# Moving the making of the sign weights into the FFN, with five smaller reorderings, in a fused attention and FFN layer

**Profile.** How to read it: one execution, slowest core, us unless ns; L and a number is a source line. 1 busy time by engine, 2 the same in 40 slices (tenths; PEclk the granted TensorE clock), 3 DMA queues, 4 the chain that set the end, 5 groups by cost and what they waited for, 6 DMA issues and landing times.

```text
span 4070.4 us, 62416 instructions; the slowest of 8 cores (4031.5 to 4070.4 us)
## 1 busy us (share of the span) xinstructions
PE 3828.6 (94%) x22924; PEld 1898.4 (47%) x22924; DVE 1615.9 (40%) x3134; ACT 1424.2 (35%) x2293; POOL 183.8 (5%) x350
## 2 busy tenths in 40 slices
PE   5999999888889999999999999998999999999997
PEld 2444444444444455555555555443444434344433
DVE  4244444654434442122211111235434666634444
ACT  2111111144545433366666666221222212111222
POOL 0000000000000000000000000000000000000110
PEclk8999999998999999999999999999999999999999
DMA  9345655688897734633322233875854535269984
GB/s 233 68 88 109 122 100 124 129 164 172 183 181 161 157 76 78 159 76 76 74 61 59 67 66 102 219 170 150 199 137 162 174 110 175 91 184 245 266 254 166
DMA packets 193257, 568.61 MB, mean 140 GB/s; under 512 B 21696, under 2 KB 99648, under 8 KB 164288
## 3 DMA queue, kind: packets, MB, share of 16 engines
q0 software_dynamic: 49824, 271.93, 35.7%
q1 hardware_dynamic: 116640, 252.82, 19.6%
q10 hardware_dynamic: 26496, 39.86, 3.0%
HBM read 626.72 MB, written 142.61 MB: 189 GB/s over the span
## 4 chain that ended last, share of the span: by engine, by line
PE 78%; DMA 13%; DVE 4%; ACT 3%; issue 2%; SPq 0%; POOL 0%; DVEq 0%; ACTq 0%; POOLq 0%
PE ps L29 76%; DMA qb<-Qs 3%; DMA wfs<-sgo 3%; PE ps L33 2%; DMA o<-out2s 2%; ACT pt L37 1%; DMA x2s<-x 1%; DMA x<-xin 1%; DVE bn L77 1%; DMA ocs<-ocs_in 1%; DMA wsl<-wv 1%; DVE blk_r L53 1%; DVE x L61 1%; DMA yfc<-ys 0%; SPq L89 0%
## 5 line engine op out<-in xcount | busy, mean ns | idle before, releaser
L29 PE MATMUL ps<-wsl,blk_r 128*128 128x512 bf16 x5120 | 1230.1, 384 | 43.4 <-DMA wsl<-wv 19.8
L29 PE MATMUL ps<-blk_r,wsl 128*128 128x512 bf16 x5120 | 1191.1, 383 | 0.2 <-DMA wsl<-wqk 0.2
L37 ACT ACTIVATE pt<-ps,qmx 128x512 bf16<-128x512 f32 (+3 forms) x1280 | 762.7, 622 | 678.4 <-PE ps L29 669.1
L29 PEld LDWEIGHTS ps<-wsl,blk_r 128*128 128x128 bf16 x5120 | 481.3, 99 | 538.8 <-issue 78.0
L29 PEld LDWEIGHTS ps<-blk_r,wsl 128*128 128x128 bf16 x5120 | 484.9, 98 | 528.8 <-issue 21.0
L29 PE MATMUL ps<-qb,k_sb 128*128 128x512 bf16 (+3 forms) x1280 | 438.6, 348 | 73.9 <-ACT pt L37 37.3
L29 PE MATMUL ps<-wsg,blk_kv 128*128 128x512 fp8e4 x2048 | 460.9, 380 | 0.0
L29 PE MATMUL ps<-wsg,blk_r 128*128 128x512 fp8e4 x2048 | 450.0, 380 | 0.0
L53 DVE TENSOR_TENSOR pt<-pt,tri 128x128 bf16<-128x128 bf16 x512 | 113.9, 225 | 803.7 <-ACT pt L37 798.1
L29 PE MATMUL ps<-v_sb,pt 128*128 128x129 bf16 x4352 | 411.4, 221 | 0.0
L29 PEld LDWEIGHTS ps<-v_sb,pt 128*128 128x128 bf16 x4352 | 318.5, 98 | 131.7 <-issue 1.0
(11 more groups left out here) (93 smaller groups left out, 1999.6 us busy)
## 6 DMA issues: line engine op xcount, KB each, us to landing
wsl<-wqk POOLq DMA_DIRECT2D x80, 1024.0 KB, 11.6
x<-xin SPq DMA_DIRECT2D x128, 512.0 KB, 9.2
wsl<-wout POOLq DMA_DIRECT2D x64, 1024.0 KB, 9.4
wsg<-wfs POOLq DMA_DIRECT2D x96, 512.0 KB, 6.2
sgw<-wffn POOLq DMA_DIRECT2D x32, 1024.0 KB, 19.5
x2s<-x SPq DMA_DIRECT2D x64, 512.0 KB, 4.2
wsl<-wv POOLq DMA_DIRECT2D x16, 1024.0 KB, 10.3
qb<-Qs SPq DMA_DIRECT2D x128, 128.0 KB, 3.6
```

The lines of the kernel that those rows point to most:

```text
L29: return lambda e: e.matmul(out, lhsT, rhs, start=start, stop=stop)
L37: return lambda e: e.activation(out, in_, func, bias=bias, scale=scale)
```

**Starting point.**

- time, median of 3: 4061.54 us
- the profiled execution's own time: 4072.01 us
- its span, slowest core (core 6): 4070.4 us (cores 4031.5 to 4070.4)
- TensorE (PE) busy: 3828.6 us, 94%
- VectorE (DVE) / ScalarE (ACT) busy: 1615.9 / 1424.2 us
- chain that ended last: PE 78%, DMA 13%, DVE 4%, ACT 3%
- signs on ScalarE, 128x1024 each: 128 of 1048 ns, 134.2 us, from 835 to 1400 us
- load of a chunk to be signed (`sgw<-wffn`): 32, landing in 9.3 / 19.5 / 28.2 us (min, median, max)
- load of a chunk of `wout`, 2570 to 3100 us: landing in 13.6 us (median)

**Computes.**

```python
def attn(x, w_in, w_out):               # 32 query heads, 8 key/value heads, head size 128
    qkv = einsum('bse,fe->bsf', x, w_in)
    ...                                 # split; rotary embedding on q and k
    scores = einsum('bqhgd,bkhd->bhgqk', qg, k) * scale
    probs = softmax(where(causal, scores, -1e30))
    out = einsum('bhgqk,bkhd->bqhgd', probs, v).reshape(B, S, E)
    return einsum('bse,fe->bsf', out, w_out)

def ffn(x, weight, bias, gate_w, in_channel_scale, out_channel_scale):
    routing = softmax(x @ gate_w.T)     # 8 experts
    in_scale, out_scale = routing @ in_channel_scale, routing @ out_channel_scale
    return x * in_scale @ sign(weight).T * out_scale + bias

x = x + layernorm(attn(layernorm(x), w_in, w_out))
x = x + layernorm(ffn(layernorm(x), weight, ...))
```

**Modification.** The side `signs` goes. Its work is done in the FFN of blocks 0 and 1: as soon as a chunk of signs has been used for the last time in a group of 512 output columns, its buffer gets the signs of the next group's chunk (`sg_make`, 4 steps later), from which TensorE reads at once; a copy is stored to `wfs` for the FFN of blocks 2 and 3. The weights to be signed have two buffers in place of three, in the room of two slots of the bf16 weights. Besides: the first projection turns (transposes) the next tile ahead of the last quarter of the present one, and each quarter waits for its own eviction only; queries have six buffers and are asked for five heads ahead; the store of a head's result is put three items later; the out-scales are cast once to device memory and then loaded through ScalarE's queue; the first half's output projection is evicted by VectorE; the norms of keys and queries are turned some steps later; the in-scale yields 3 steps' worth for 2, and the norms beside the last projections start later.

```diff
-            xt_tile[t] = xt_ready[tb]
+            xt_tile[t, c] = [ev]
...
     def w_next(g, c, free):
-        if g >= F_FIRST:
+        if g >= F_FIRST + 8:
             if g + 2 < len(groups):
                 w_load(g + 2, c, free)
+        elif g >= F_FIRST:
+            s8_free[c] = free
+            n = (g - F_FIRST) * 4 + c + 4
+            if n < 32:
+                at(step[0] + 4, lambda: sg_make(n))
+            else:
+                w_load(F_FIRST + 9, c, free + s8_kept[c])
         elif g == F_FIRST - 1:
-            q = 2 * slot(g, c)
-            for n in (q, q + 1):
-                w_load(F_FIRST + n // 4, n % 4, free)
+            if slot(g, c) >= 2:
+                sg_load(slot(g, c) - 2, free)
+            else:
+                for d in (2 * slot(g, c), 2 * slot(g, c) + 1):
+                    s8_free[d] = free
+                    at(step[0] + (2 if d == 0 else 8 if d == 1 else 10 if d == 2 else 17), lambda d=d: sg_make(d))
...
-    def signs():
...
+    def sg_load(n, free):
+        sg_in[n] = load("gpsimd", sgw[n % 2][:, :], wffn[n // 4, n % 4], f"sgw{n % 2}", free)
+
+    def sg_make(n):
+        c = n % 4
+        a = None
+        for q in range(4):
+            cs = slice(q * 1024, (q + 1) * 1024)
+            a = act(f_sign8(wsg[c][:, cs], sgw[n % 2][:, cs]), [sg_in[n]] + s8_free[c] + s8_kept[c])
+        w_tok[F_FIRST + n // 4, c] = a
+        sg_made[n % 2] = a
+        if n + 2 < 32:
+            sg_load(n + 2, [a])
+        else:
+            for d in (2 * (n % 2), 2 * (n % 2) + 1):
+                w_load(F_FIRST + 8, d, [a])
+        t = load("scalar", wfs[n // 4, c], wsg[c][:, :].bitcast(BF16), f"sgo{c}", [a])
+        sg_tok[n // 4, c] = t
+        s8_kept[c] = [t]
...
-        ev = act(f_acopy(bufs[n][:, :], b.f), [tk] + o2_free.get((k, n), []))
+        w = [tk] + o2_free.get((k, n), [])
+        if tb < 2:
+            ev = dve(f_vcopy(bufs[n][:, :], b.f), w)
+        else:
+            ev = act(f_acopy(bufs[n][:, :], b.f), w)
...
-            n = k % 4
+            n = k % len(qb)
...
-                q_load(k + 3)
+                q_load(k + 5)
...
+            todo.setdefault(cur[0] + 3, []).append(lambda: stored(tb, h, n, ev))
...
+        cst["o"] = load("gpsimd", ocb[:, :, :], ocs_in[:, :, :], "co")
...
-                yield 2
+                yield 3
...
-        yield 26
+        yield 36
...
-        ocs_tok[n] = load("gpsimd", ocs[n][:, :], ocs_in[groups[g][1]], f"co{n}", ocs_free[n])
+        ocs_tok[n] = load("scalar", ocs[n][:, :], ocb[groups[g][1]], f"co{n}", [cst["o"]] + ocs_free[n])
...
-    def next_tile(t):
...
+    def next_tile(t, c):
+        if c == 0:
+            if t + 3 < 8:
+                ln1_load(t + 3)
+            if t == 2:
+                for d in range(2):
+                    w_load(1, d, [])
+        if c == 3 and t + 1 < 8:
+            run(ln1_back(t + 1, "aaaa"))
+            if t + 2 < 8:
+                run(ln1_front(t + 2))
...
-        Side("signs", signs(), 802, 1262, 33),
-        Side("att0", attention(0, 64), 802, 1512, att_total((0, 1))),
+        Side("att0", attention(0, 64), 806, 1512, att_total((0, 1))),
...
-    at(786, turned_norms)
-    at(790, lambda: (spread_norms(0), bound(0), bound(1)))
+    at(794, turned_norms)
+    at(799, lambda: (spread_norms(0), bound(0), bound(1)))
```

More of the change, by code:

```diff
@@ L221, in build_program @@
     ys = scr("ys", [1024, E], BF16)
+    ocb = scr("ocb", [8, 128, 512], BF16)
     wfs = scr("wfs", [8, 4, 128, 2048], BF16)
@@ L245, in build_program @@
     wsg = [al(f"wsg{i}", [128, 4096], FP8, offset=W0 + i * 4 * K) for i in range(8)]
-    sgw = [al(f"sgw{i}", [128, 4096], BF16, offset=K1 + i * 8 * K) for i in range(3)]
-    sgo = [al(f"sgo{i}", [128, 4096], FP8, offset=K1 + (24 + 4 * i) * K) for i in range(2)]
+    sgw = [al(f"sgw{i}", [128, 4096], BF16, offset=W0 + (16 + 8 * i) * K) for i in range(2)]
     x1 = [al(f"x1_{i}", [128, E], F32, offset=o) for i, o in enumerate((K1, R2, K0))]
     xl1 = [al(f"xl1_{i}", [128, E], BF16, offset=V1 + i * 8 * K) for i in range(2)]
-    qb = [al(f"qb{i}", [128, 512], BF16, offset=R1 + i * K) for i in range(4)]
+    qb = [al(f"qb{i}", [128, 512], BF16, offset=R1 + n * K) for i, n in enumerate((0, 1, 2, 3, 16, 17))]
     pt = [al(f"pt{i}", [128, 512], BF16, offset=R1 + (4 + i) * K) for i in range(10)]
@@ L258, in build_program @@
     qsu = [al(f"qsu{i}", [128, 512], BF16, offset=R1 + (18 + i) * K) for i in range(6)]
-    rec = [al(f"rec{i}", [128, 4], F32, offset=R1 + (16 + i) * K) for i in range(2)]
+    rec = [al(f"rec{i}", [128, 4], F32, offset=R1 + 31 * K + 544 + 32 * i) for i in range(2)]
     ast = [al(f"ast{i}", [128, 512], BF16, offset=R1 + (24 + i) * K) for i in range(3)]
@@ L443, in slot, with eight @@
         return [[0, 1, 2, 3], [4, 5, 0, 1]][g][c] if g < 2 else (c + 2) % 4
+    def eight(g):
+        return 0 if g < F_FIRST + 8 else (g - F_FIRST + 1) % 2
     def chunk(g, c):
@@ L447, in chunk @@
             return wsl[slot(g, c)]
-        return wsg[(g - F_FIRST) % 2 * 4 + c]
+        return wsg[eight(g) * 4 + c]
     w_tok = {}
@@ L461, in w_load @@
             i = groups[g][1]
-            w_tok[g, c] = load("gpsimd", chunk(g, c)[:, :].bitcast(BF16), wfs[i, c], f"ws{(g - F_FIRST) % 2 * 4 + c}",
+            w_tok[g, c] = load("gpsimd", chunk(g, c)[:, :].bitcast(BF16), wfs[i, c], f"ws{eight(g) * 4 + c}",
                                free + [sg_tok[i, c]])
     def w_next(g, c, free):
-        if g >= F_FIRST:
+        if g >= F_FIRST + 8:
             if g + 2 < len(groups):
                 w_load(g + 2, c, free)
-        elif g == F_FIRST - 1:
-            q = 2 * slot(g, c)
-            for n in (q, q + 1):
-                w_load(F_FIRST + n // 4, n % 4, free)
+        elif g >= F_FIRST:
[5 more added lines that the diff above has]
+                w_load(F_FIRST + 9, c, free + s8_kept[c])
+        elif g == F_FIRST - 1:
+            if slot(g, c) >= 2:
[4 more added lines that the diff above has]
+                    at(step[0] + (2 if d == 0 else 8 if d == 1 else 10 if d == 2 else 17), lambda d=d: sg_make(d))
         else:
@@ L482, in build_program @@
     sg_tok = {}
-    def signs():
[L485 to L508, removed]
+    sg_in = {}
+    sg_made = [None, None]
+    s8_free = [[] for _ in range(4)]
+    s8_kept = [[] for _ in range(4)]
+    def sg_load(n, free):
[16 more added lines that the diff above has]
+        s8_kept[c] = [t]
     k_ready = {0: [], 1: []}
@@ L632, in pass_c @@
             b = bs[j]
-            if c == 0 and before:
-                before(tb * 4 + j)
+            if before:
+                before(tb * 4 + j, c)
             if kind == "f" and c == 0 and j == 0 and tb != 1 and g + 1 < len(groups):
@@ L645, in pass_c @@
                 if q == 0:
-                    w = [w_tok[g, c]] + (xt_tile[tb * 4 + j] if kind == "v" else a_tok[kind, tb][c])
+                    w = [w_tok[g, c]] + (xt_tile[tb * 4 + j, c] if kind == "v" else a_tok[kind, tb][c])
                     if c == 0:
@@ L731, in attention @@
         if lo == 0:
-            for k in range(3):
+            for k in range(5):
                 q_load(k)
@@ L741, in attention @@
         norm = {}
+        cur = [0]
         def scores(it):
             k, tb, h, kc, j = it
-            qn = k % 4
+            qn = k % len(qb)
             if kc == 0:
-                q_load(k + 3)
+                q_load(k + 5)
             c0 = j * 128
@@ L811, in turned, with stored @@
             b.free = [ev]
+            todo.setdefault(cur[0] + 3, []).append(lambda: stored(tb, h, n, ev))
+        def stored(tb, h, n, ev):
             st = load("sync", As[tb, :, h * 512:(h + 1) * 512], ast[n][:, :], f"as{n}", [ev])
@@ L823, in attention @@
         while n < len(items) or todo:
+            cur[0] = n
             if n < len(items):
@@ L976, in ln23_side @@
     def ln23_side(tbs):
+        ln23_o(tbs[0] * 4)
         ln23_x(tbs[0] * 4)
-        ln23_o(tbs[0] * 4)
-        yield 26
+        yield 36
         for tb in tbs:
@@ L1158, in build_program @@
     run(ln1_front(0))
-    def next_tile(t):
[L1162 to L1169, removed]
+    run(ln1_back(0, "aaaa"))
+    run(ln1_front(1))
+    def next_tile(t, c):
[9 more added lines that the diff above has]
+                run(ln1_front(t + 2))
     def first_over():
@@ L1199, in ln1_b4 @@
         kv_over[1] = p.now("sT", "sV")
+        ones_in(1)
     LN1 = 10
@@ L1205, in build_program @@
         Side("ln1e", ln1_b4(), 738, 798, 4 * 4 + 2 * 6 + 4),
-        Side("signs", signs(), 802, 1262, 33),
-        Side("att0", attention(0, 64), 802, 1512, att_total((0, 1))),
+        Side("att0", attention(0, 64), 806, 1512, att_total((0, 1))),
         Side("att1", attention(64, 128), 1538, 2040, att_total((2, 3))),
-        Side("ln23a", ln23_side((0, 1)), 2058, 2540, 26 + 8 * T23 + 64),
-        Side("ln23b", ln23_side((2, 3)), 2568, 3050, 26 + 8 * T23 + 64),
```

(11 more changed lines are left out.)

**Predicted.** TensorE was taken to bound the kernel, losing nearly everything to waiting and the clock that falls with it. The sum was 4061 - 80 - 20 - 8 + 10 = about 3963 us, range 3915 to 4015.

**Effect.** The edit cost 1.2% of the run time.

The changed kernel takes 4096.16 us (median of 3 runs, 4094.88 to 4128.53) for 4061.54 us before: ratio 1.0119, with a 95% interval of 1.0088 to 1.015 (the two medians alone differ by 34.6 us, 0.9%). It is slower by 1.2%, where 2.4% less had been forecast, and lies outside the range. The profiled execution took 4094.88 us, its slowest core (core 4) 4093.3 us.

What follows compares the result with a forecast made beforehand.

Steps and rivals of the forecast that it cites:

- The step that failed: FFN of blocks 0 and 1: sign loads landing in about 14 us block ScalarE some 3 us per group; 10 to 20 us charged.
- The DMA share: FFN taking the signs in: its share of 0.39 rises by about 0.4, still under the load of the signs' present stage.
- The attention of half 1: Where signs were made, 800 to 1400 us: signs out, more query buffers and later norm steps give 75 to 85 us back.
- The start and the scales: Start without waits for each tile's evictions, scales without GpSimd's queue: waits of 18 and 9 us, 20 counted together.
- VectorE's eviction of the first output projection: Second attention half: VectorE's eviction relieves ScalarE, perhaps 8 us won.
- The wider spacing of the in-scales: FFN: the in-scales' wider spacing gives some 5 us back against the charge there.
- The strongest way to end slower: FFN transfers saturate, loads land in 28 us, ScalarE's queue stops in all eight groups; about 130 us lost for 100 won, 4095 us.

**Why the prediction was wrong.**

**The forecast** was 3963 us: 80 us won in the attention of half 1, 20 at the start and the end, 8 in the first output projection, and 10 lost in the FFN. The kernel took 4096 us for 4062 (medians), with a ratio over its runs of 1.0119.

**The main cause** is the price of the FFN. Making the signs there lengthened that stage by 90 us (494 to 584) and the way into it by 12, and gave all the gain back. With 30 of the 32 cast loads of 1 MB taken away, and everything else left, 64 + 16 = 80 of these 102 us came back and the kernel took 3991 us for 4070 before the change. With three quarters of ScalarE's sign work taken away for 28 of the 32 chunks, nothing did (598 us). So 80 us are the loads'; ScalarE's 125 us gave nothing back while the loads were there, and TensorE's waits in the changed kernel's FFN name no sign.

**The step that failed** is the one that charged 10 to 20 us for the FFN: it priced these loads by their own landing, as some 3 us per group in which ScalarE stands at a sign. That part was about right: they landed in 13.1 us in the median (14 had been assumed), and ScalarE waited 11.2 us for them in the whole stage (5 to 22 on the eight cores). What was left out is what they do to the transfers that were there already. A store of 128 KB of results, which landed in 2.2 us in the median and 8.7 at most before, took up to 28.3 us; the three buffers of results ran out (more were not tried), and VectorE waited 48.7 us for them, where it had not waited before, and 38.4 us for the norms' input (19.1 before). VectorE works in order, so the statistics of the norms came late; ScalarE works in order, so the evictions of the out-scales behind the norms' step came late; TensorE waited 33.1 us for those (1.1 before) and 20.7 us for the norms, in all 92 us for 22, and its granted clock over this stage, 1.00 before the change, was 0.91, with 19 us more of busy time. With the stores of results left out the stage was 25 us shorter, and the loads of the norms took over as what VectorE waits for. In the longest of TensorE's waits (18 us) such a load landed even later than the store that held VectorE. So both kinds of late transfer hold the stage, and what each costs alone is not shown. The Trainium skill states in "DMA: Bandwidth & Descriptors" (section "Issuing engines are not separate DMA queues") that transfers issued by different engines run on the same 16 DMA engines and interleave. By that rule a cast on GpSimd's queue can delay a store on another, and the traces agree: the stores landed after up to 28.3 us beside the casts, and after 8.1 us at most with 30 of the 32 taken away.

**The DMA share misled.** It was 0.39 before and 0.66 after in the same 100 us, and the estimate was that this stays under the load of the old place of the signs (0.82). It does; by the rows the difference is in what waits. Beside the attention the waits were for small query loads, and could be seen before the change; in the FFN the norms have one buffer for their input and the results have three, and late landings there become waits of VectorE.

**The attention of half 1** was right: 910 to 826 us, 84 for the 75 to 85 forecast. TensorE's waits there for queries (28.4 us) are gone, and those for exponentials fell from 25.0 to 0.6 us. What part of it is owed to the six query buffers and the later stores was not tried apart from the signs.

**The start and the scales** were right in kind and size: at full clock the first exponential comes at 800 us for 821, and with the order of the first projection put back alone it comes at 815 to 823; the last stage is 3 us shorter, with no wait for scales. But in the profiled execution six of the eight cores were granted a clock of 0.81 from about 89 to 249 us and reached that point at 829 us. These 29 us compare with the 34.6 us by which the median is above the old one. In the run with the median time two cores took 4085 and 4095 us at a mean clock of 0.97, and the other six 4057 to 4070 us. The low clock isn't shown to belong to the change, nor to be independent of it: with the order of the start put back it showed on four cores, in an execution in which it lasted to past 700 us, and the profiles of five other kernels with the new order showed it on none; but each of the three runs of the changed kernel has two cores or more at a mean clock of 0.962 to 0.973, and the unchanged kernel has such cores (0.973 and 0.974) in one of its nine runs on another chip. The kernel that differs from the changed one by an earlier cast of the scales alone (some 5 us), profiled without the low clock, has a ratio of 1.0 (0.9986 to 1.0014). So gain and loss of the change about cancel, and most of the difference measured is that clock, as far as these runs show. The Trainium skill's "TensorE: Matmul & The Clock Gate" (section "Seeing it yourself") describes a limiter that sets 13/16 of the clock, 81.2%, on a whole die and keeps it while the load lasts. The level agrees with the 0.81 here; the rest does not: two of one die's four cores stayed at full clock, and core 4 got it back at 249 us while TensorE was busy without a gap.

**VectorE's eviction of the first output projection** gave nothing (844 to 843 us, 8 forecast). ScalarE's busy time per 100 us fell from 66.7 to 63.5 in the mean of eight stretches, but TensorE's waits for exponentials stayed (29.1 us before, 27.4 after, each at most 0.7 us). **The wider spacing of the in-scales** (some 5 us forecast) left TensorE's waits for them in the FFN as they were, 15.4 us before and 14.9 after; it was not tried alone.

**The second output projection** was not in the sum and lost 13 us. Putting the norms' old pace and order back made it 16 us longer, so they are not why; casting the scales earlier gave 5 of the 13 us back; the rest is open, as are the 26 us by which the FFN stays above its old 494 us with 30 of the loads taken away (ScalarE's signs and their stores are still there).

**Put together**, against the forecast: 80 us more in the FFN than the 10 charged, 12 on the way into it, 13 in the second output projection, 8 that VectorE's eviction did not give and about 29 of low clock, less some 8 us that the attention and the start gave beyond their terms, make about 134 us, close to the 133 between 3963 and 4096.

**The strongest way to end slower** had been put at 4095 us, by sign loads that land in 28 us and stop ScalarE. The time came out so, but by luck and not by that way: no sign load took longer than 19.8 us on any core of the profile, and ScalarE waited for them 22 us at most.

**What to carry to other kernels.**

When work with heavy transfers is moved beside another stage, price it by what it does to the small transfers that are there already: for each, how long may it take before its ring of buffers runs out, and which engine's in-order queue stands still then. Taking the loads away while the compute stays, and the other way round, tells in two runs which of them a stage pays for. And compare stages core by core: an end-to-end difference of 1% here was, as far as the profile shows, largely a clock that some cores had for 160 us.

**What was not expected of the hardware.**

A granted clock of 0.81, which is neither of the two levels (1.2 and 2.4 GHz), held for 160 us: matmuls that took 7.07 us per 32 at full clock took 8.56 us, on six of eight cores, from about 89 to 249 us, with TensorE busy throughout. It came in some executions and not in others: kernels with the same start had it on six cores or on none.
